# Products of constant tables into an unread PSUM bank, in TensorE's waits around the image DFT, the mode mixing and layer 1's first rows

## The chip, the cores and the metric

The kernel runs on one core of one Trainium2 chip, as one launch over a batch of eight images. The metric is device time in microseconds: 8206.11 us, the median of three runs (8202.25 to 8210.97). A single core has five engines that run side by side and meet through semaphores: TensorE (matrix products into PSUM), VectorE (DVE), ScalarE (ACT), GpSimd (POOL) and SyncE (SP), which only issues DMAs here.

## What is computed

The input is x, 8 images of 256x256 pixels with 64 channels in f32. Four layers follow one another, each in the form x + layer(group_norm(x)). The reference, cut to what matters:

```python
x = x + _L0_conv_ref(_gn(x), ...)    # wavelet filter bank, dense product, gelu
x = x + _L1_conv_ref(_gn(x), ...)    # spectral layer
x = x + _L2_conv_ref(_gn(x), codebook)   # nearest of 512 codes, looked up
x = x + _L3_conv_ref(_gn(x), ...)    # 3x3 convolution

def _L1_conv_ref(x, weights_real, weights_imag):
    x_ft = jnp.fft.rfft2(xc, norm='ortho')
    Wc = (weights_real + 1j * weights_imag).astype(jnp.complex64)
    out_modes = jnp.einsum('bixy,ioxy->boxy', x_ft[:, :, :modes, :modes], Wc)
    out_ft = out_ft.at[:, :, :modes, :modes].set(out_modes)
    y = jnp.fft.irfft2(out_ft, s=(h, w), norm='ortho')
```

Layer 1 is the one that the change is about: only 16x16 modes of the transform are kept (`modes` is 16), each is multiplied by a 64x64 complex matrix of its own, and the result is transformed back. As so few modes are kept, all transforms are products with small tables of cosines and sines.

## The kernel before

One image lives in SBUF at a time, as the tile X (128 partitions by 32768 f32 values). Each image passes five phases, and every phase ends with a barrier of all five engines (`barrier`, lines 325 to 333): an engine drains, adds one to `s_bar` and waits until all five have done so. The order on each engine is written out by hand; nothing is reordered. TensorE's program is `first(b)` (layers 0 and 1, lines 586 to 789) and `second(b)` (layers 2 and 3, with the next image's loading and filtering in between, lines 791 to 881). The last products of layer 2 and of the convolution are outside the change. Names and lines of what it touches, in TensorE's order:

- **Layer 0 with the row DFT** (`layer0_steps`, 646 to 662). 16 chunks of 4 blocks. For block m TensorE waits until DVE has formed the layer's output (`s_x1`) and transposes it (line 653), forms the products of a block two further on, and then the row DFT of the block before (`row_dft`, 631 to 644), for which DVE must have stored the low half of the transposed block (`s_xtl`). In the last chunk, whose calls have `last` set, the blocks m = 2 and 3 have no product of their own left. After it stands one more `row_dft` (line 677) and barrier 1.
- **Image DFT** (713 to 735). Nine steps g. Each has four transposes of 128x128 f32 (line 717), which ACT copies out of banks 0 and 1 (line 1050), and for the group before eight products of 64 columns in f32 (line 732). In step 1 the mean of the statistics is formed (line 552), in step 2 the variance (line 556): DVE first aggregates its measurements (line 1292), ACT takes the root (line 951). In step 6 stands `fold_sides(0)` (line 687), four products of 256 columns in f32, from which DVE makes the first half of the mode vectors (`mode_vectors`, 1432 to 1455).
- **Mode mixing** (737 to 750). `mix_modes(j)` (line 698) is 32 products of a 128x128 f16 weight matrix with 4 columns. Four of them run, then `fold_sides(1)`, then TensorE waits for the second half of the mode vectors (`s_dv`), mixes j = 4 and 5, turns half of the results (`turn_modes(0)`, line 709, 96 products of 64 columns in f32), mixes j = 6 and 7, waits for ACT's copies (line 1061, `s_oms`), turns the other half, and meets barrier 2. The weights come as eight DMAs of 1 MB from `mode_halves` (`fetch`, line 435): j = 0 to 3 during layer 0, j = 4 and 5 once the last transposes of the DFT are done, j = 6 and 7 once the buffers of j = 0 and 1 are free.
- **Column synthesis** (`columns_synthesis`, 753 to 759). Eight blocks of 32 products with 64 columns f16 (line 757), one PSUM bank each. ACT copies each block in f16 (line 1070) and DVE forms the low half (line 1478, `s_zl`). TensorE waits for all eight low halves (line 785).
- **Layer 1's rows** (`layer1_rows`, 761 to 779). 16 rows of 4 f32 products of 512 columns (line 769) and 24 f16 products (line 776). ACT and DVE empty four banks per row.

Bank 0 serves the layer 0 products, the transposes of the DFT and the first block of the synthesis. `conv_hi` and `score_hi` are f16 tables formed once at the start of the program and only read afterwards.

Of the kernel before, what the change touches and what calls it, by code (L numbers as in the profile page):

```python
# [36 lines left out]
def fused_layers(nc, x, dense, dense_bias, mix_low, mix_high, modes, codes, codes_t, conv, conv_bias,  # L37
# [4 lines left out]
    with ctx:  # L42
        def sb(name, shape, dt=F32):
            return ctx.enter_context(nc.sbuf_tensor(name, shape, dt))

        def sem(name):
            return ctx.enter_context(nc.semaphore(name))
# [19 lines left out]
        score_hi = sb("score_hi", [P, NCODE], F16)  # L67
# [4 lines left out]
        conv_hi = sb("conv_hi", [P, 6, P], F16)  # L72
# [15 lines left out]
        def bank(i, n=1):  # L88
            return PS[:, i * 512:(i + n) * 512]
# [7 lines left out]
        def modes_in(s, yh):  # L97

            return bank(4 + 2 * s + yh).rearrange("p (o y) -> p o y", y=8)
# [139 lines left out]
        s_zl = sem("column_synthesis_low_stored")  # L239
# [46 lines left out]
        def chunk_at(place):  # L286

            return (place + 1) * 2048 if not isinstance(place, int) else (place + 1) % CHUNKS * 2048
# [11 lines left out]
        def st_base(b, layer):  # L300
            return (b * 4 + layer) * NST
# [19 lines left out]
        def past(eng):  # L321

            eng.sem_inc(s_past, 1)  # L323

        def barrier(eng, b, n, drained=True):

            past(eng)
            if drained:
                eng.drain().then_inc(s_bar, 1)  # L329
            else:  # L330
                eng.sem_inc(s_bar, 1)
            eng.wait_ge(s_bar, (b * PHASES + n + 1) * ENGINES)
            past(eng)
# [134 lines left out]
        def _(pe):  # L468
# [72 lines left out]
            def turn(b, n):  # L541
# [5 lines left out]
                    t = pe.transpose(bank(4 + m % 2)[:, i * P:(i + 1) * P], res[m][:, i * P:(i + 1) * P], id32[:])  # L547
                t.then_inc(s_ct, 1)

            def mean(b, layer):  # L550
                pe.wait_ge(s_st, st_base(b, layer) + 1)
                pe.matmul(bank(7)[:, 0:1], grp[:], agg[:, 0:1], start=True, stop=True).then_inc(s_st, 1)
# [5 lines left out]
            def stats(b, layer):  # L558
                mean(b, layer)
                variance(b, layer)  # L560
# [25 lines left out]
            def first(b):  # L586
# [14 lines left out]
                for g in range(16):  # L601
# [3 lines left out]
                    for half in range(2):  # L605
                        for m in range(4):
                            t = pe.matmul(bank(2 + g % 2)[half * C:(half + 1) * C, m * P:(m + 1) * P],
                                          mbt[g % 2][:, m, half * C:(half + 1) * C], mixw[:, half, :],
                                          start=True, stop=True)
# [21 lines left out]
                def row_dft(c, m, u):  # L631

                    n = (b * CHUNKS + c) * 4 + m
                    pe.wait_ge(s_xtl, n + 3)
                    if m == 0:
                        pe.wait_ge(s_fac, b * CHUNKS + c + 1)
                    for kk in range(2):
                        at = (2 * m + kk) * 64
                        for j in range(2):
                            pe.matmul(bank(6 + u)[:, at:at + 64], x1t_hi[m % 2][:, 2 * kk + j, :], dfw[:, j, :],  # L640
                                      start=j == 0, stop=False, skip_group_check=True)
                            t = pe.matmul(bank(6 + u)[:, at:at + 32], x1t_lo[m % 2][:, 2 * kk + j, :],
                                          dfw[:, j, 0:32], start=False, stop=j == 1, skip_group_check=True)
                    t.then_inc(s_fa, 1)

                def layer0_steps(c, u, first, last):

                    for m in range(4):
                        n = (b * CHUNKS + c) * 4 + m
                        pe.wait_ge(s_x1, n + 1)  # L650
                        pe.wait_ge(s_xtl, n + 1)
                        for i in range(4):
                            t = pe.transpose(bank(4 + m % 2)[:, i * P:(i + 1) * P],
                                             x1b[m % 2][:, i * P:(i + 1) * P], id32[:])
                        t.then_inc(s_xt, 1)
                        if not (last and m >= 2):
                            at = chunk_at(c) + (m + 2) * 512 if m < 2 else chunk_at(c + 1) + (m - 2) * 512
                            product(n + 2, (m + 2) % 4, (at, (b * CHUNKS + c) * 2 + (m + 2) // 2), first and m < 2)
                        if m:
                            row_dft(c, m - 1, u)  # L660
                        elif not first:
                            row_dft(c - 1, 3, 1 - u)
# [11 lines left out]
                        layer0_steps(2 * c2 + u, u, False, False)  # L674
                layer0_steps(CHUNKS - 2, 0, False, False)
                layer0_steps(CHUNKS - 1, 1, False, True)
                row_dft(CHUNKS - 1, 3, 1)
                barrier(pe, b, 1)


                def fold_sides(half):

                    pe.wait_ge(s_bd, b * 2 + half + 1)
                    past(pe)
                    sides = both_dft.rearrange("p (y q n) -> p y q n", q=2, n=32)
                    for q in range(2):
                        t = pe.matmul(bank(6)[0:C, 256 * half:256 * half + 256], id32[:, q * C:(q + 1) * C], sides[:, :, q, :],
                                      start=q == 0, stop=q == 1)
                    t.then_inc(s_ff, 1)

                def mix_modes(j):

                    i = j % 6
                    loads = 2 if i < 2 else 1
                    pe.wait_ge(s_wld[i], (b * loads + j // 6 + 1) * 16)
                    for md in range(32):
                        k = j * 32 + md
                        t = pe.matmul(bank(2 + k // 128)[:, 4 * (k % 128):4 * (k % 128) + 4], WB[i][:, md],
                                      DV16[:, :, k:k + 1], start=True, stop=True)
                    t.then_inc(s_om, 1)  # L700

                def turn_modes(half):

                    pe.wait_ge(s_oms, b * 6 + 3 * half + 3)
                    past(pe)
                    for s, src in enumerate((om, om2)):
                        for y in range(8 * half, 8 * half + 8):
                            for k in range(3):
                                t = pe.matmul(modes_in(s, half)[32 * k:32 * k + 32, :, y % 8], src[:, y, :, :], fld[:],
                                              start=True, stop=True)  # L710
                    t.then_inc(s_ot, 1)

                for g in range(9):
# [15 lines left out]
                    for yy in range(2):  # L729
                        y = 2 * (g - 1) + yy  # L730
                        for part in range(2):
                            t = pe.matmul(bank(4 + y // 8)[:, (y % 8) * 64:(y % 8 + 1) * 64],
                                          aft[(g - 1) % 2][:, 2 * yy + part, :], dfh[:, ds(part, 2, 2), :],
                                          start=part == 0, stop=part == 1)
# [4 lines left out]
                for j in range(4):  # L739
                    mix_modes(j)  # L740
                fold_sides(1)
                pe.wait_ge(s_dv, b * 14 + 14)
                past(pe)
                mix_modes(4)
# [1 line left out]
                turn_modes(0)  # L746
                mix_modes(6)
                mix_modes(7)
                turn_modes(1)
                barrier(pe, b, 2)  # L750


# [29 lines left out]
                    columns_synthesis(g)  # L782
                pe.wait_ge(s_iw, 16 * (b + 1))
                pe.wait_ge(s_iy, b + 1)
                pe.wait_ge(s_zl, b * 8 + 8)
                past(pe)
                for m in range(16):
# [1041 lines left out]
```

## Time and profile before

| | us |
|---|---|
| median of 3 runs | 8206.11 |
| lowest and highest | 8202.25, 8210.97 |
| the profiled execution, device time | 8213.84 |
| its span, first to last instruction | 8212.0 |
| TensorE busy (share) | 7571.7 (92%) |
| TensorE weight loads busy | 3979.8 (48%) |
| DVE busy | 7073.5 (86%) |
| ACT busy | 5800.1 (71%) |
| POOL busy | 3275.8 (40%) |
| DMA, mean | 59 GB/s |

The times come from one profiled execution. TensorE's products are pipelined and their ends are modelled, so the distance between two starts is a better price for a product than its duration. The granted clock is the share of TensorE's full speed that the chip let it have: 1.00 is 2.4 GHz, 0.50 is 1.2 GHz, and values between them are stretches with both. An idle time ahead of an instruction is given in square brackets with what ended it; "issue" stands for nothing that the profile shows, and a q behind an engine's name for its instruction stream. L1050 is line 1050. A row on a stretch of time gives its start and end, its length, the busy time (and number of instructions) of TensorE's products, TensorE's weight loads, DVE, ACT and POOL, and then the granted clock, the busy share of the DMA engines and GB/s; a sum row adds the busy times of the stretches that were asked for together, ahead of it their total length.

### The profile page before, as it was taken

The numbers are of one execution on the slowest core, as the hardware profiler recorded it, in microseconds if no ns is written. First come the engines' busy times: TensorE is split into PE (matmuls) and PEld (weight loads), VectorE is DVE, ScalarE is ACT, GpSimd is POOL, SyncE is SP. The second block draws the span as 40 slices with busy tenths as digits, with TensorE's granted clock in tenths as the row PEclk, the third lists the DMA queues.
The fourth block names the chain that finished last, engine by engine and source line by source line (L and its number), as shares of the span: only waits on it lengthen the run. The fifth ranks groups of instructions, "written<-read, shape, count | busy, mean of one in ns | idle before, by whom it ended". The sixth has DMA issues, their size and how long they took to land. (4 is left out here: it accounts for less than half of the span.)

```text
span 8212.0 us, 209758 instructions
## 1 busy us (share of the span) xinstructions
PE 7571.7 (92%) x65648; PEld 3979.8 (48%) x65648; DVE 7073.5 (86%) x15707; ACT 5800.1 (71%) x10034; POOL 3275.8 (40%) x2964
## 2 busy tenths in 40 slices
PE   3889998899999999999999999999999899998999
PEld 2543456434564345633456334563355533565334
DVE  7879898798888988799887998879988799887984
ACT  3679747796478954689547994579945699467972
POOL 5424454244432444334443344424444244542430
PEclk6889999899999999899998999989999899998999
DMA  8100261002610035100451005410053100621002
GB/s 197 55 33 2 48 164 46 23 2 67 170 43 3 2 86 151 43 2 2 103 134 43 2 2 123 115 43 2 2 140 103 38 2 9 154 81 38 1 8 76
DMA packets 1039441, 483.26 MB, mean 59 GB/s; under 512 B 738944, under 2 KB 1004384, under 8 KB 1028192
## 3 DMA queue, kind: packets, MB, share of 16 engines
q1 hardware_dynamic: 1038432, 470.73, 21.7%
q8 instruction: 520, 8.52, 0.4%
q14 instruction: 489, 4.01, 0.2%
HBM read 295.29 MB, written 175.37 MB: 57 GB/s over the span
## 5 line engine op out<-in xcount | busy, mean ns | idle before, releaser
L813 PE MATMUL PS<-score_hi,R 64*128 64x512 f16 x8192 | 1578.0, 383 | 3.3 <-DVE negsharp L1528 3.1
L1095 ACT ACTIVATE SCR<-SCR,negsharp 128x512 fp8e4<-128x512 f32 x2048 | 1330.4, 711 | 0.0
L1095 ACT ACTIVATE SCR<-R,negsharp 128x512 fp8e4<-128x512 f32 x2048 | 1329.4, 710 | 0.1
L1528 DVE CUSTOM_DVE_ANT_0 R<-PS,SCR 128x512 f32<-128x512 f32 x2048 | 1319.6, 685 | 11.2 <-PE PS L813 6.1
L1528 DVE CUSTOM_DVE_ANT_0 SCR<-PS,SCR 128x512 f32<-128x512 f32 x2048 | 1319.6, 685 | 7.6 <-issue 4.5
L1682 POOL TENSOR_TENSOR R<-X,tiny 128x1024 f16<-128x1024 f32 x240 | 454.7, 1894 | 2084.3 <-PE PS L813 2084.3
L946 ACT ACTIVATE R<-PS 128x512 f32<-128x512 f32 x512 | 305.7, 597 | 1235.8 <-PE PS L547 1235.8
L513 PE MATMUL PS<-R,conv_hi 128*128 128x512 f16 x3072 | 1017.2, 385 | 48.6 <-POOL R L1629 48.6
L1159 DVE BATCH_NORM_STATS2 bnst<-X 128x6 f32<-128x512 f32 x1280 | 847.3, 686 | 14.4 <-ACT X L909 6.6
L843 PE MATMUL PS<-R,code_hi 128*64 128x512 fp8e4 x4096 | 827.1, 400 | 11.6 <-DVE X L1535 11.1
L813 PEld LDWEIGHTS PS<-score_hi,R 64*128 64x128 f16 x8192 | 400.7, 94 | 862.0 <-DVE negsharp L1528 415.3
L843 PE MATMUL PS<-R,code_lo 128*64 128x512 fp8e4 x4096 | 800.6, 387 | 0.0
L813 PE MATMUL PS<-score_lo,R 64*128 64x512 f16 x4096 | 783.0, 378 | 0.0
L829 PE MATMUL PS<-id,SCR 128*128 128x128 f32 x4096 | 680.4, 287 | 22.3 <-ACT SCR L1095 22.2
L1103 ACT ACTIVATE R<-PS 128x512 int32<-128x512 int32 x1024 | 610.2, 596 | 81.8 <-PE PS L829 10.9
L829 PEld LDWEIGHTS PS<-id,SCR 128*128 128x128 f32 x4096 | 431.3, 141 | 465.9 <-issue 436.4
L513 PE MATMUL PS<-R,conv_lo 128*128 128x512 f16 x1536 | 591.1, 385 | 0.0
L622 PE MATMUL PS<-X,dnf 128*128 (+1 forms) x1024 | 551.0, 620 | 29.2 <-ACT R L992 28.5
L1687 POOL TENSOR_TENSOR R<-SCR,R 128x1024 f16<-128x1024 f32 x240 | 513.2, 2138 | 62.7 <-POOL SCR L1683 62.7
L1657 POOL TENSOR_TENSOR SCR<-SCR 128x512 f16<-128x512 f32 x256 | 297.6, 1162 | 577.5 <-ACT SCR L996 577.5
L524 PE MATMUL PS<-R,conv_hi 64*64 64x512 f16 x3072 | 514.5, 385 | 0.0
L522 PE MATMUL PS<-R,conv_hi 64*64 64x512 f16 x3072 | 514.4, 385 | 0.0
(205 smaller groups left out, 16633.5 us busy)
## 6 DMA issues: line engine op xcount, KB each, us to landing
SCR<-x SPq DMA_DIRECT2D x450, 352.0 KB, 4.5
out<-R SPq DMA_DIRECT2D x256, 512.0 KB, 3.2
R<-mode_halves SPq DMA_DIRECT2D x48, 1024.0 KB, 4.9
row_bands<-SCR SPq DMA_DIRECT2D x120, 256.0 KB, 4.3
R<-row_bands SPq DMA_DIRECT2D x48, 512.0 KB, 5.4
SCR<-mode_halves SPq DMA_DIRECT2D x16, 1024.0 KB, 5.8
R<-x SPq DMA_DIRECT2D x30, 352.0 KB, 4.6
R<-modes SPq DMA_DIRECT2D x8, 1024.0 KB, 8.2
```

The costliest lines, as they stand in the source:

```text
L513: t = pe.matmul(dst, conv_both[w][0][:, tap, C * j:C * j + P], taken(src, u, slice(0, P), k0 + 1, count, tap, j), start=first and i == 0, ...
L522: pe.matmul(dsts[j][even], conv_both[w][1][C:P, tap, :], taken(src, u, slice(C, P), k0, count, tap, j), start=first[j] and i == 0, stop=la ...
L524: t = pe.matmul(dsts[j][odd], conv_both[w][1][0:C, tap, :], taken(src, u, slice(0, C), k0 + 2, count, tap, j), start=first[j] and i == 0, ...
L622: pe.matmul(bank(m), dnf[:], X[:, ds(at[0], 512)], start=True, stop=False, skip_group_check=True)
L813: t = pe.matmul(bank(2 * (k % 3) + q), left[c % 2][rows, pix], table[rows, :], start=i == 0, stop=i == 2)
L829: t = pe.transpose(bank(6)[:, at:at + P], OH[k % 3][t2], id32[:])
L843: t = pe.matmul(bank(7)[q * C:(q + 1) * C, :], table[:, part, :], ot[:, :, q, :, part], start=part == 0 and table is code_hi, stop=part == ...
L1095: act.activation(OH[k % 3][t2].bitcast(F8), sharp[(2 * k + t2) % 16], ACT.Exp, bias=negsharp[:, k % 8, t2:t2 + 1], scale=-1.0, saturate=Fa ...
L1103: act.activation(OTw[g % 4].bitcast(I32), bank(6).bitcast(I32), ACT.Copy).then_inc(s_tc, 1)
L1159: return dve.bn_stats(bnst[:, at:at + 6] if isinstance(at, int) else bnst[:, ds(at, 6)], src)
L1528: dve.tensor_tensor_reduce(sharp[(2 * k + t2) % 16], bank(2 * (k % 3) + t2), code_bias, -SHARP, FAR, ALU.add, ALU.min, negsharp[:, k % 8, ...
L1687: pool.tensor_tensor(XL[u], XN[u], XH[u], ALU.subtract).then_inc(s_xl, 1)
```

## The change

A helper `keep_clock(n)` issues n products of `conv_hi` (128x128) with `score_hi` (128x512), f16, into bank 0. Nobody reads them, and they raise no semaphore. It is called in seven places, all on TensorE: 4 products ahead of the last block's transposes in layer 0, 4 ahead of the last `row_dft`, 5 ahead of barrier 1, 7 behind `fold_sides(1)`, 5 ahead of `turn_modes(1)`, 8 ahead of barrier 2, and 4 behind the column synthesis. The last of these stands behind a new wait for the first low half of the synthesis, `s_zl` at `b * 8 + 1`. That is 37 products an image. No other engine's program changes.

```diff
--- before.py
+++ after.py
@@ -547,6 +547,11 @@
                     t = pe.transpose(bank(4 + m % 2)[:, i * P:(i + 1) * P], res[m][:, i * P:(i + 1) * P], id32[:])
                 t.then_inc(s_ct, 1)
 
+            def keep_clock(n):
+
+                for _ in range(n):
+                    pe.matmul(bank(0), conv_hi[:, 0, :], score_hi[:], start=True, stop=True)
+
             def mean(b, layer):
                 pe.wait_ge(s_st, st_base(b, layer) + 1)
                 pe.matmul(bank(7)[:, 0:1], grp[:], agg[:, 0:1], start=True, stop=True).then_inc(s_st, 1)
@@ -647,6 +652,8 @@
 
                     for m in range(4):
                         n = (b * CHUNKS + c) * 4 + m
+                        if last and m == 3:
+                            keep_clock(4)
                         pe.wait_ge(s_x1, n + 1)
                         pe.wait_ge(s_xtl, n + 1)
                         for i in range(4):
@@ -674,7 +681,9 @@
                         layer0_steps(2 * c2 + u, u, False, False)
                 layer0_steps(CHUNKS - 2, 0, False, False)
                 layer0_steps(CHUNKS - 1, 1, False, True)
+                keep_clock(4)
                 row_dft(CHUNKS - 1, 3, 1)
+                keep_clock(5)
                 barrier(pe, b, 1)
 
 
@@ -739,6 +748,7 @@
                 for j in range(4):
                     mix_modes(j)
                 fold_sides(1)
+                keep_clock(7)
                 pe.wait_ge(s_dv, b * 14 + 14)
                 past(pe)
                 mix_modes(4)
@@ -746,7 +756,9 @@
                 turn_modes(0)
                 mix_modes(6)
                 mix_modes(7)
+                keep_clock(5)
                 turn_modes(1)
+                keep_clock(8)
                 barrier(pe, b, 2)
 
 
@@ -782,6 +794,9 @@
                     columns_synthesis(g)
                 pe.wait_ge(s_iw, 16 * (b + 1))
                 pe.wait_ge(s_iy, b + 1)
+                pe.wait_ge(s_zl, b * 8 + 1)
+                past(pe)
+                keep_clock(4)
                 pe.wait_ge(s_zl, b * 8 + 8)
                 past(pe)
                 for m in range(16):
```

## Rows read from the trace of the kernel before

**Rows 1.** Page, 40 slices of the span: granted TensorE clock in tenths
```profile
PEclk6889999899999999899998999989999899998999
```

**Rows 2.** Stretches, busy us by engine, then granted clock; last: eight DFTs
```profile
1420.00:1423.70 3.70, 3.27 (x41) 2.35 (x38) 3.70 (x9) 3.12 (x6) 0.00 (x0) 1.00 0.03 9
1428.11:1451.31 23.20, 23.20 (x105) 21.33 (x105) 6.36 (x19) 6.26 (x10) 0.00 (x0) 0.50 0.09 28
...
sum 164.53, PE 164.07 PEld 150.74 DVE 50.85 ACT 50.09 POOL 0.00; mean PE 20.51 PEld 18.84 DVE 6.36 ACT 6.26 POOL 0.00
```

**Rows 3.** TensorE in time order, second image: start, duration, line, tiles, [idle before]
```profile
1426.47 0.20 PE L640 MATMUL PS<-dfw,SCR 128*128 128x64 f16 x1 [1.09 <-DVE SCR L1386]
...
1428.11 1.97 PE L717 MATMUL PS<-id,SCR 128*128 128x128 f32 x8 [1.25 <-DVEq L329]
...
1459.24 1.85 PE L698 MATMUL PS<-SCR 128*128 128x4 f16 x64 [2.43 <-DVE SCR L1455]
...
1468.11 3.57 PE L709 MATMUL PS<-fld,SCR 128*32 128x64 f32 x96 [1.66 <-ACT SCR L1061]
1473.90 2.96 PE L757 MATMUL PS<-idh,SCR 96*32 96x64 f16 x136 [2.23 <-DVEq L329]
1477.70 3.39 PE L757 MATMUL PS<-idh,SCR 96*32 96x64 f16 x120 [0.84 <-issue]
```

**Rows 4.** TensorE in time order, third image, where the clock had risen
```profile
2449.00 1.08 PE L687 MATMUL PS<-SCR,id 128*64 128x256 f32 x4
2450.01 1.10 PE L732 MATMUL PS<-dfh,SCR 128*128 128x64 f32 x8
2450.95 0.65 PE L717 MATMUL PS<-id,SCR 128*128 128x128 f32 x4
2451.43 1.96 PE L732 MATMUL PS<-dfh,SCR 128*128 128x64 f32 x16
```

**Rows 5.** Stretches of the third image, columns as in rows 2
```profile
2447.70:2453.22 5.52, 5.52 (x44) 4.86 (x44) 2.23 (x8) 1.79 (x3) 0.00 (x0) 1.00 0.15 21
2453.22:2456.69 3.47, 3.47 (x130) 3.44 (x129) 0.69 (x1) 0.00 (x0) 0.00 (x0) 1.00 0.93 392
...
2458.00:2464.70 6.70, 4.50 (x142) 4.51 (x145) 1.73 (x6) 0.28 (x2) 0.00 (x0) 0.50 0.81 334
```

**Rows 6.** TensorE in time order, start of the first image's conv
```profile
960.99 0.63 PE L513 MATMUL PS<-R,conv_lo 128*128 128x512 f16 x1
961.41 1.06 PE L513 MATMUL PS<-R,conv_hi 128*128 128x512 f16 x2
...
965.46 0.38 PE L513 MATMUL PS<-R,conv_lo 128*128 128x512 f16 x1
965.68 0.60 PE L513 MATMUL PS<-R,conv_hi 128*128 128x512 f16 x2
```

**Rows 7.** All engines in time order, second image, start of the DFT
```profile
1428.12 1.89 DVE L1292 BATCH_NORM_AGGREGATE agg<-bnst 128x2 f32<-128x384 f32 x1 [0.34 <-DVEq L329]
...
1433.97 1.28 ACT L951 ACT_TABLE_LOAD   x1
```

**Rows 8.** Stretches: fold waits; turnings; synthesis to rows; rows 1 and 2
```profile
sum 31.79, PE 12.33 PEld 4.67 DVE 18.77 ACT 7.27 POOL 0.00; mean PE 1.54 PEld 0.58 DVE 2.35 ACT 0.91 POOL 0.00
...
470.47:473.33 2.86, 2.86 (x96) 2.62 (x96) 0.00 (x0) 0.00 (x0) 0.00 (x0) 0.66 0.03 6
...
sum 56.18, PE 56.15 PEld 53.09 DVE 0.00 ACT 0.00 POOL 0.00; mean PE 3.51 PEld 3.32 DVE 0.00 ACT 0.00 POOL 0.00
...
sum 71.76, PE 55.03 PEld 52.03 DVE 43.88 ACT 37.88 POOL 4.22; mean PE 6.88 PEld 6.50 DVE 5.49 ACT 4.74 POOL 0.53
...
483.93:489.29 5.36, 5.36 (x57) 2.41 (x57) 2.51 (x6) 2.48 (x6) 0.00 (x0) 1.00 0.00 0
...
sum 56.58, PE 56.57 PEld 23.36 DVE 20.08 ACT 19.86 POOL 0.00; mean PE 7.07 PEld 2.92 DVE 2.51 ACT 2.48 POOL 0.00
```

**Rows 9.** Stretch of the second image, DMA share and GB/s last
```profile
1456.00:1460.00 4.00, 1.57 (x31) 0.79 (x30) 1.92 (x6) 0.43 (x2) 0.00 (x0) 0.50 0.96 391
```

## Prediction

> **What bounds the kernel now.** I read the page first: beside its span of 8212.0 us, the row of the granted TensorE clock, mostly 9 tenths and never steadily full [rows 1]. The next view was the granted clock in stretches of time around one dip, and then TensorE's order of work there. Three stages lie one behind the other, each closed by a barrier of all engines: the image DFT, the mode mixing, layer 1's rows with the column synthesis ahead of them. The reader is to see in the rows of the second image that its whole DFT, 23.20 us, runs at a granted clock of 0.50, the 1.2 GHz level, although TensorE is busy in all of it [rows 2]. The clock was at 1.00, the 2.4 GHz level, in layer 0 up to 1423.70 [rows 2]; it fell over three short waits of TensorE: one ahead of the last transposes, 1.09 us ahead of the last row DFT and 1.25 us at the barrier [rows 3]. Over all eight images the DFT takes 164.53 us [rows 2]. TensorE is what the DFT waits for: DVE and ACT are busy for 6 us each of its 20 [rows 2]. So here the clock, and not only the work, sets the time. The same products at the 2.4 GHz level stand in the third image, whose clock rose during its DFT [rows 4, 5].
>
> The change adds products only. Each is 128x512 f16 and has two prices by the conv stage's products of that shape: the row of one and the row of two differ by 0.43 us at the low clock (1.06 less 0.63) and by 0.22 at the high one (0.60 less 0.38) [rows 6]. At these prices the groups of 4, 5, 7 and 8 take 0.9, 1.1, 1.5 and 1.8 us at the high clock, 1.7, 2.2, 3.0 and 3.4 at the low one. No wait or DMA is moved; the one added wait, for the first low half of the column synthesis, is a wait that TensorE would reach anyway a few instructions later, and nothing but its own products is queued behind it. Bank 0 is free in each place. Nobody reads the products, so what they cost is only how late they make TensorE.
>
> **1. Image DFT.** Ahead of it stand 4 products in the wait for the last transposes, 4 in that of 1.09 us for the last row DFT, and 5 at the barrier, in a wait of 1.25 us [rows 3]. At the high clock 0.9 us fits in the first two; 1.1 us and the drain behind it about fill the third, so I charge 0.1 us an image there, -0.8 us in all (bounds 0 and 0.3 an image). I expect the clock to come into the DFT at 2.4 GHz and to stay, for in the third image the DFT, once raised, was granted 1.00 from 2447.70 to its end and the mixing behind it too [rows 5]. Price at that clock: a group's transposes 0.48 us (2450.95 to 2451.43), its products 0.94 (2450.01 to 2450.95), the fold 1.01 (2449.00 to 2450.01) [rows 4]. Eight groups are 3.8 + 7.5 us, the fold 1.0, the mean and variance products about 0.5. Then what is late next: DVE's aggregation of the statistics takes 1.89 us from the barrier [rows 7], and behind two groups' transposes (0.96 us) TensorE waits some 0.95 for it, which the low clock hides today. ACT loads a table for 1.28 us behind its third copy [rows 7]; the fourth copy then comes about when TensorE wants it, which I allow 0.3 for. Sum 14.1 us an image (bounds 13.7, without that stall, and the 18.5 that an image reaches today with its last quarter at the high clock). 164.5 - 8 x 14.1 = **51.7 us gained**, the main term.
>
> The Trainium skill speaks against this: "TensorE: Matmul & The Clock Gate", Part 4, says that TensorE does not come to its full clock in transposes; half of the DFT's instructions are transposes. The trace of the third image, granted 1.00 over DFT work with transposes in it, does not agree so far, but that stretch is 5.5 us long and holds the fold; by the page the sum would be that of rival A below.
>
> **2. Mode mixing.** A mixing product has 4 columns and costs the same at either clock: 128 of them took 3.47 us at 1.00 [rows 5]. By the third image the clock falls in or right behind them: it is 0.50 from 2458.00 on [rows 5]. So the first products of the change that run cold are probably the 7 behind the second fold. From that fold to the next mixing the eight images take 31.79 us [rows 8], 3.97 each, of which 2.43 is the wait for DVE [rows 3]. If the clock holds, it is 3.5; if it falls behind the fold, 1.0 for the fold and 3.0 for the 7 products give 4.1; if before it, about 4.9. I take 4.4: 31.8 - 8 x 4.4 = **3.4 us lost**. But I expect those 7 products, which follow the fold without a pause, to bring the clock up for the turning of the modes. Sixteen turnings take 56.18 us now [rows 8]. At 0.50 one takes some 3.6. The first image's second one took 2.86 at a mean of 0.66 [rows 8]: 0.32 of it, 0.92 us, at the high clock, so that at 37 ns each 52 of its 96 products fell in the other 1.94, and 44 in 0.92: 21 ns each, 2.0 us a turning. I take 2.3, as some begin cold: 56.2 - 16 x 2.3 = **19.4 us gained** (bounds 24 and 0). The 5 products lie in the wait of 1.66 ahead of the second turning and the 8 in the 2.23 at the barrier [rows 3]: hidden when warm (1.1, 1.8), 0.5 and 1.3 us late when cold. The next bound is the transfer of the last 4 MB of mode halves, issued once the last transposes are done: at 391 GB/s [rows 9] 10.7 us, and ahead of it an estimated 1.3 us. Last transposes 11.9 us into the DFT put its end at 23.9; the third megabyte is wanted at 14.1 + 3.5 + 4.4 + 1.8 + 2.3 = 26.1. It stays hidden, by 2.2 us.
>
> **3. Column synthesis and the first rows.** From the barrier to the first row the images take 71.76 us [rows 8], 9.0 each. Half of it is the low clock; but there is also a gap of 0.84 us in which TensorE waited for nothing that the profile shows, 3.80 us after the start (1473.90 to 1477.70) [rows 3], which I leave in place. Behind it four of the eight blocks remain: 0.4 for the first one's products, 0.6 for ACT's copy, four times 0.69 for DVE (43.88 us of DVE over 64 blocks [rows 8]): 3.8 + 0.4 + 0.6 + 2.8 = 7.6; I take 7.8. 71.8 - 8 x 7.8 = **9.4 us gained** (bounds 0 and 16). The 4 products fit in the 1.6 us or more for which the low halves are late. The first two rows take 56.58 us over the images, 5.36 where the granted clock was 1.00 [rows 8]. I take 5.5: 56.6 - 8 x 5.5 = **12.6 us gained** (bounds 0 and 13.7).
>
> **Sum.** -0.8 + 51.7 - 3.4 + 19.4 + 9.4 + 12.6 = 88.9 us. Of the profiled execution's 8213.84 us that leaves 8125; that execution is 7.7 us above the median of 8206.11, so against the median it is **8117 us**. The stages behind (scores, conv) are the same instructions, and move as a block.
>
> **Rivals.**
> A. The clock comes into the DFT at the high level and falls in it again, since there are 0.95 us of waiting and transposes at its start. Against: [rows 5]. For: in the second image transposes and small products fill TensorE for 23 us and never raise the clock [rows 2]. The DFT then keeps most of its 164.5 us (I leave it 8 of the 51.7); the rest stands: 88.9 - 44 = 45, **8161 us**.
> B. The DFT gains, but the clock stays down behind the mixing and each later group of products runs cold and sticks out of its wait: 0.6 (of 7), 0.5 (of 5), 1.3 (of 8) and 0.1 us (of 4), 2.5 an image, 20 us. 51.7 - 0.8 - 20 = 31, **8175 us**. For: 0.50 from 2458.00 for 6.7 us [rows 5].
> C. Slower than before. The clock falls at every place as it does now, since the added products only fill part of each wait. Then 4, 4 and 5 products at 0.43 us need 1.7, 1.7 and 2.2 where about 1.3 (the wait and the tail of the product before it) is free: 0.4 + 0.4 + 0.9 us, and with B's 2.5 it is 4.2 an image: 34 us, **8240 us**. It decides as soon as the granted clock at the first of the three waits is 0.50: above 0.3 us per product the groups no longer fit. Against: the layer 0 work right before them is granted full speed in today's run.
> D. No change that can be measured: A and B together, the DFT gaining 8 us and the later groups costing 20. 8 - 0.8 - 20 = -13, **8219 us**. It needs the clock to be lost at the DFT's start and again behind the mixing, so it is rarer than either.
>
> **Chances.** Forecast 0.66, A 0.12, B 0.10, D 0.04, C 0.08. A measurement of this kernel tells about 0.2%, 16 us, from no change. Faster 0.88 (forecast, A, B), same 0.04 (D), slower 0.08 (C). The range goes down to 8100, with the better bounds of the turning, the DFT and the synthesis (5 + 3 + 7 us and some), and up to 8175, past A and to B; what is left out is C, D and half of B, under 2 in 10.
>
> **What would show it.** In the changed kernel's profile: the DFT stretch at a clock of 1.00 and 14 us (A: 0.50 to 0.65 and 18 or more); a gap ahead of the mean product of nearly 1 us, ended by DVE; the 7 products at 0.43 us each and the turnings near 2.1 us; the first row 2.7 us long in every image; the barrier ahead of the DFT released by DVE, not by TensorE. The forecast is wrong if the granted clock is 0.50 when the DFT begins, or if TensorE is the last engine at the two barriers by more than some tenths of a us.

## The result, and the profile after it

| | before | after |
|---|---|---|
| median of 4 runs, us | 8206.94 | 8132.02 |
| lowest and highest | 8202.25, 8210.97 | 8131.04, 8133.75 |
| the profiled execution, its span | 8213.84, 8212.0 | 8133.75, 8131.8 |
| TensorE busy | 7571.7 | 7539.2 |

The changed kernel takes 0.9912 of the time before [0.9901, 0.9924]: it is 74.9 us faster. The forecast was 8117 us, 89 us faster, with a range of 8100 to 8175. The range holds the result; the forecast gain was 14 us too large. The profiled spans differ by 80.2 us, and the stages below are read from those two executions.

The page's row of the granted clock, which answers to [rows 1], is now full but for the start:

```profile
PEclk6899999999999999999999999999999999999999
```

The stretches of time of the changed kernel, read as [rows 2] and [rows 8]. In this order: the eight image DFTs, the second folds with the wait behind them, the sixteen turnings, the synthesis up to the first row, and the first two rows.

```profile
431.43:444.78 13.35, 12.69 (x104) 11.84 (x105) 6.20 (x19) 6.04 (x10) 0.00 (x0) 1.00 0.04 6
1420.57:1435.33 14.76, 12.76 (x104) 11.87 (x105) 6.07 (x19) 6.04 (x10) 0.00 (x0) 1.00 0.03 11
...
3407.14:3425.37 18.23, 16.00 (x104) 14.65 (x105) 6.06 (x19) 6.04 (x10) 0.00 (x0) 0.81 0.11 41
...
7380.21:7393.43 13.22, 12.72 (x104) 11.87 (x105) 6.07 (x19) 6.04 (x10) 0.00 (x0) 1.00 0.05 7
sum 123.03, PE 109.20 PEld 101.66 DVE 48.70 ACT 48.33 POOL 0.00; mean PE 13.65 PEld 12.71 DVE 6.09 ACT 6.04 POOL 0.00
...
sum 35.23, PE 34.76 PEld 12.78 DVE 18.77 ACT 7.30 POOL 0.00; mean PE 4.34 PEld 1.60 DVE 2.35 ACT 0.91 POOL 0.00
...
sum 44.81, PE 38.19 PEld 35.66 DVE 0.00 ACT 0.00 POOL 0.00; mean PE 2.39 PEld 2.23 DVE 0.00 ACT 0.00 POOL 0.00
...
sum 55.86, PE 39.62 PEld 31.77 DVE 39.75 ACT 33.04 POOL 4.22; mean PE 4.95 PEld 3.97 DVE 4.97 ACT 4.13 POOL 0.53
...
sum 42.83, PE 42.82 PEld 19.27 DVE 20.07 ACT 19.86 POOL 0.00; mean PE 5.35 PEld 2.41 DVE 2.51 ACT 2.48 POOL 0.00
```

The first numbers of the sums, set against those of before:

| over 8 images, us | before | after | gain | forecast |
|---|---|---|---|---|
| last row DFT to first transposes | 11.65 | 13.89 | -2.2 | -0.8 |
| image DFT | 164.53 | 123.03 | 41.5 | 51.7 |
| second fold to next mixing | 31.79 | 35.23 | -3.4 | -3.4 |
| 16 turnings | 56.18 | 44.81 | 11.4 | 19.4 |
| synthesis to first row | 71.76 | 55.86 | 15.9 | 9.4 |
| first two rows | 56.58 | 42.83 | 13.8 | 12.6 |

The first line is the distance from the start of the row DFT's last 64-column product to the start of the first transposes, read in TensorE's rows of every image. The gains add up to 77 of the 80.2 us; the 13 rows of layer 1 that follow the first two take 278.8 us in both. So the gain stands in the stages that it was forecast for. Two terms fall short, by 10.2 and 8.0 us, and the synthesis makes up for 6.5 of them. (An f32 product stands twice in TensorE's rows: the four products that the program issues at line 732 for a group are eight rows, the 48 of a turning are 96. Counts of products in this text are counts of rows.) TensorE in time order, the second image, shows the places where they fall short (columns as in [rows 3]):

```profile
1418.87 1.24 PE L553 MATMUL PS<-score_hi,conv_hi 128*128 128x512 f16 x5
1420.57 1.16 PE L726 MATMUL PS<-id,SCR 128*128 128x128 f32 x8 [0.46 <-PEq L329]
1422.23 0.38 PE L557 MATMUL PS<-agg,grp 128*128 128x1 f32 x2 [0.50 <-DVE agg L1307]
...
1431.13 1.05 PE L696 MATMUL PS<-SCR,id 128*64 128x256 f32 x4 [1.49 <-DVE SCR L1440]
...
1440.71 2.29 PE L553 MATMUL PS<-score_hi,conv_hi 128*128 128x512 f16 x7
1443.21 1.84 PE L707 MATMUL PS<-SCR 128*128 128x4 f16 x64 [0.21 <-DVE SCR L1470]
1444.98 1.76 PE L718 MATMUL PS<-fld,SCR 128*32 128x64 f32 x82
1447.63 0.49 PE L718 MATMUL PS<-fld,SCR 128*32 128x64 f32 x14 [0.90 <-issue]
...
1455.78 2.91 PE L769 MATMUL PS<-idh,SCR 96*32 96x64 f16 x194 [0.39 <-DVEq L329]
1460.41 1.07 PE L769 MATMUL PS<-idh,SCR 96*32 96x64 f16 x62 [1.71 <-issue]
```

The 23.20 us of this DFT [rows 2] are 14.76 now, all at a granted clock of 1.00. But ahead of the first fold (line 696, before 687) TensorE waits 1.49 us for DVE's copy of the image DFT (line 1440, before 1425). What DVE did meanwhile, in time order:

```profile
1427.25 0.16 DVE L1434 TENSOR_SCALAR moved<-PS 128x1 f32<-128x1 f32 x1
1430.30 0.69 DVE L1440 COPY SCR<-PS 128x512 f32<-128x512 f32 x1 [2.89 <-issue]
```

DVE stood still for 2.89 us and waited for nothing that the profile shows. Between these two instructions ends the body of DVE's loop over the images: `first(b + 1)` is its last part, `second(b)` its first. The same gap stands in images 2 to 7, 2.88 to 3.12 us each. In images 1 and 8 DVE's program doesn't jump back at this place; they have no such gap, and their DFTs take 13.35 and 13.22 us. The kernel before shows 3.60 us at this place, ended by TensorE's products at line 732:

```profile
1440.29 0.69 DVE L1425 COPY SCR<-PS 128x512 f32<-128x512 f32 x1 [3.60 <-PE PS L732]
```

There TensorE was late, with 3.60 and 3.61 us in images 1 and 8 too, and whatever DVE does at the jump was covered. In image 4 of the changed kernel TensorE's wait is 1.72 us, and the clock is lost in it: the two stretches are from the start of the DFT to the wait, and from the fold to the end.

```profile
3407.14:3417.00 9.86, 8.56 (x72) 8.17 (x72) 3.14 (x10) 5.44 (x9) 0.00 (x0) 1.00 0.01 3
3418.40:3425.37 6.97, 6.97 (x31) 6.15 (x30) 2.23 (x8) 0.60 (x1) 0.00 (x0) 0.50 0.27 102
```

In images 3 and 7 the clock still was at 1.00 when the wait ended, and fell some 2 us later:

```profile
2412.32:2424.90 12.58, 10.40 (x84) 9.51 (x85) 4.56 (x14) 5.45 (x9) 0.00 (x0) 1.00 0.01 3
2425.10:2429.13 4.03, 4.03 (x21) 4.03 (x21) 1.31 (x6) 0.60 (x1) 0.00 (x0) 0.50 0.43 140
```

In images 2, 5 and 6 it was held in spite of waits of 1.49 to 1.71 us.

### The profile page after: what moved, and what is told of

Same layout as the page of the kernel before. It is cut to its first block and busy times, and to the rows that moved or that the text cites. A ratio compares the mean times of both kernels' runs of the same rounds, so it can differ in the third digit from the quotient of the medians.

```text
span 8131.8 us, 210358 instructions
## 1 busy us (share of the span) xinstructions
PE 7539.2 (93%) x65944; PEld 3905.6 (48%) x65944; DVE 7069.9 (87%) x15707; ACT 5793.4 (71%) x10034; POOL 3274.2 (40%) x2964
## 5 line engine op out<-in xcount | busy, mean ns | idle before, releaser
L513 PE MATMUL PS<-R,conv_hi 128*128 128x512 f16 x3072 | 1016.7, 385 | 48.7 <-POOL R L1644 48.7
```

What stands on the lines that cost most here:

```text
L513: t = pe.matmul(dst, conv_both[w][0][:, tap, C * j:C * j + P], taken(src, u, slice(0, P), k0 + 1, count, tap, j), start=first and i == 0, ...
```

## Experiments

The theory after the result: the added products keep TensorE's clock up, and the DFT's shortfall is DVE's jump back of its loop, by its own length and by the clock that is lost in the wait or just behind it. Rivals: the gain comes from something else that the added instructions shift; the clock falls in the DFT by itself, at the statistics or in the transposes (A). All ratios are against the kernel before, run on the same chip. The chips differ a little: the kernel before takes 8209.10 us on that of the first four experiments, 8202.68 on that of the next four and 8206.81 on that of the last two.

**Only the groups ahead of the DFT** (e1_front). 4, 4 and 5 stay:

```diff
@@ mixing and synthesis
                 fold_sides(1)
-                keep_clock(7)
...
-                keep_clock(5)
                 turn_modes(1)
-                keep_clock(8)
                 barrier(pe, b, 2)
...
-                pe.wait_ge(s_zl, b * 8 + 1)
-                past(pe)
-                keep_clock(4)
```

> Only the three groups ahead of the image DFT (4, 4 and 5 products). If the granted clock is what the change gains by, this keeps the DFT's part alone: the eight DFTs take about 123 us as in the changed kernel instead of 164.5, the barrier costs 0.3 us an image, the column synthesis and the first two rows stay near their 71.8 and 56.6 us. 8207 - 41 + 2 = 8168 us (8160 to 8176), and what it gains and what the other four groups gain alone add up to the whole change's 75 us. Rival, that the groups depend on each other (the clock behind the DFT needs the DFT to be at full clock, and the other way round): the two parts add up to less than 60 us.

Measured: 8160.37 us (8156.07 to 8164.99), ratio 0.9940 [0.9923, 0.9956]. The eight DFTs take 129.24 us, 6 more than in the whole change, with the clock lost in five of them; the sixteen turnings take 54.04, close to their old 56.18; the first two rows 53.27, against 56.58. The synthesis was expected to stay near its 71.8 us and did not:

```profile
sum 58.71, PE 42.72 PEld 40.55 DVE 41.60 ACT 35.97 POOL 4.22; mean PE 5.34 PEld 5.07 DVE 5.20 ACT 4.50 POOL 0.53
```

13 of the 15.9 us that the whole change gains there come without any product behind the DFT.

**Only the groups behind the DFT** (e2_back). 7, 5, 8 and 4 stay:

```diff
@@ layer 0's last chunk
-                        if last and m == 3:
-                            keep_clock(4)
...
-                keep_clock(4)
                 row_dft(CHUNKS - 1, 3, 1)
-                keep_clock(5)
                 barrier(pe, b, 1)
```

> Only the four groups behind the image DFT (7, 5, 8 and 4 products). Theory of the clock: the DFTs stay at 155 to 165 us, the waits behind the second fold cost 3 us in all, the 16 turnings gain some 11 us, the synthesis 16, the first rows 14: 8207 - 37 = 8170 us (8162 to 8180). Theory on the gaps of TensorE without a releaser (instructions that are not there yet): 13 products fewer stand ahead of the turnings, so the gaps move 13 products later: from behind the 82nd to behind the 95th of the first turning, and from behind the 194th to behind some 207th of the synthesis. Rival, that the gaps are set by time or by the weights' DMA: they stay where they are.

Measured: 8169.83 us (8156.41 to 8172.25), ratio 0.9946 [0.9930, 0.9963]. The DFTs take 164.10 us, as before, and the synthesis 56.66. So the DFT's gain belongs to the 13 products ahead of it, and to nothing behind. The medians of the two parts lie 48.7 and 39.3 us below that of before, 88.0 together, where 75 were expected: each part works by itself, and they overlap by 13 us, as the synthesis gains 13 us in the one and 15 in the other. The TensorE rows of the second image tell something else:

```profile
1456.61 1.99 PE L714 MATMUL PS<-fld,SCR 128*32 128x64 f32 x96
1458.53 0.47 PE L703 MATMUL PS<-SCR,R 128*128 128x4 f16 x12
1460.11 1.53 PE L703 MATMUL PS<-SCR,R 128*128 128x4 f16 x52 [1.11 <-issue]
...
1468.72 3.25 PE L765 MATMUL PS<-idh,SCR 96*32 96x64 f16 x220 [0.39 <-DVEq L329]
1473.35 0.69 PE L765 MATMUL PS<-idh,SCR 96*32 96x64 f16 x36 [1.37 <-issue]
```

The gap that stood behind 82 of the turning's 96 products now stands behind the turning and 12 mixing products: 14 + 12 = 26 products later. The one in the synthesis has moved from the 194th to the 220th product, by 26 as well. The edit takes 13 products out of the loop's body and 13 out of the copy of `first` that stands ahead of the loop, 26 in all. I had expected a shift by 13. The other experiments bear the count out. This is the gap in the synthesis of images 2 to 8, wherever an image has one, with the products that each kernel has more or fewer ahead of it than the changed kernel:

| kernel | in the copy ahead of the loop | in the body, up to the gap | gap expected behind | seen behind |
|---|---|---|---|---|
| changed, e3_narrow, e4_jump, e5_jump_later | 0 | 0 | 194 | 194 |
| e1_front | -24 | -20 | 238 | 238 (image 8 alone) |
| e2_back | -13 | -13 | 220 | 220 |
| e6_later_4 | -1 | -1 | 196 | 196 |
| e7_conv_too | -1 | -1 + 14 | 182 | 182 |
| e9_best | 0 | 14 | 180 | 180 |
| e10_fold_4 | -3 | -3 + 14 | 186 | 186 |

A gap that is so exactly tied to the number of instructions ahead of it sits at a place of the instruction stream, not at an operation.

**The same 37 instructions, 4 columns wide** (e3_narrow). If the clock is the cause, the DFT must fall back; if shifted instructions are, nothing changes:

```diff
-                    pe.matmul(bank(0), conv_hi[:, 0, :], score_hi[:], start=True, stop=True)
+                    pe.matmul(bank(0)[:, 0:4], conv_hi[:, 0, :], score_hi[:, 0:4], start=True, stop=True)
```

> All seven groups, each product with 4 columns instead of 512: as many instructions in the same places, but hardly any work. Theory of the clock: the granted clock falls at the same places as before the change, and nothing is gained: 8207 us (8200 to 8213), DFTs about 160 to 165 us. Rival, that the gain is from the instructions themselves (where the stream of instructions is cut, or TensorE staying awake by any instruction): the time is that of the changed kernel, 8132.

Measured: 8195.55 us over 10 runs (8179.16 to 8204.51), ratio 0.9981 [0.9972, 0.9991]. The stretches of the eight DFTs, the first and the sum:

```profile
431.90:455.15 23.25, 23.19 (x105) 21.31 (x105) 6.36 (x19) 6.26 (x10) 0.00 (x0) 0.50 0.09 26
...
sum 164.44, PE 164.37 PEld 151.21 DVE 50.78 ACT 50.11 POOL 0.00; mean PE 20.55 PEld 18.90 DVE 6.35 ACT 6.26 POOL 0.00
```

164.44 us against 164.53 before: the DFT's gain is the clock. The 13.5 us that are left of the gain were not expected by either theory. They stand in the synthesis (60.24 us against 71.76) and the first rows (47.59 against 56.58), less 5.4 us that the turnings lose. So of the 29.7 us that the changed kernel gains in these two stages 20.5 come also with products that do hardly any work, and only the other 9.2 ask for their work. The gap is behind the 82nd product of the turning here too, where it was in the changed kernel:

```profile
1458.03 3.00 PE L718 MATMUL PS<-fld,SCR 128*32 128x64 f32 x82
1461.84 0.49 PE L718 MATMUL PS<-fld,SCR 128*32 128x64 f32 x14 [0.81 <-issue]
...
1471.64 6.65 PE L769 MATMUL PS<-idh,SCR 96*32 96x64 f16 x256 [1.92 <-DVEq L329]
```

and the synthesis, slow as it is in this image (6.65 us for its products), has none. In all three of these experiments the gap that the kernel before has behind the 136th product of the synthesis is gone from there, and in all three the synthesis is faster. That fits gaps that moved with the instructions and the clock that follows them; no run isolates it.

**DVE's DFT steps ahead of its jump** (e4_jump). The copy, the first mode vectors and the second copy go from the start of `second` to the end of `first`, with the same order of DVE's instructions. Only the jump moves:

```diff
@@ DVE, end of first(b)
                 dve.tensor_scalar(shift, mg, -1.0, None, ALU.mult)
+                store_image_dft(b, 0)
+                mode_vectors(b, 0)
+                store_image_dft(b, 1)
@@ DVE, start of second(b)
-                store_image_dft(0)
-                mode_vectors(0)
-                store_image_dft(1)
                 mixed_sum(0)
                 mode_vectors(b, 1)
```

> The changed kernel, with DVE's two copies of the image DFT and the first half of the mode vectors moved from the start of the loop's body to its end, so that DVE's jump back lies behind them; the order of DVE's work is the same. Theory: in images 2 to 7 the fold waits up to 2 us for DVE, which is late by the 2.9 us of its jump, and in three of these images the clock falls in that wait. Then every DFT takes the 13.3 us of images 1 and 8, 107 us in all instead of 123, and the kernel 8132 - 16 = 8116 us (8112 to 8120), with no DFT below a granted clock of 0.95. Rival, that DVE is late by its own chain of statistics and the clock falls by itself at the DFT's start: the DFTs stay at 120 us or more and the time at 8128 to 8134.

Measured: 8146.38 us (8144.81 to 8147.94), ratio 0.9923 [0.9907, 0.9940]. The DFTs are what the theory said, all at a granted clock of 1.00; the time isn't. First the stretches of the DFTs, then those of the second folds:

```profile
1419.86:1433.08 13.22, 12.72 (x104) 11.86 (x105) 6.07 (x19) 6.04 (x10) 0.00 (x0) 1.00 0.06 11
...
sum 105.83, PE 101.75 PEld 94.88 DVE 48.60 ACT 48.37 POOL 0.00; mean PE 12.72 PEld 11.86 DVE 6.07 ACT 6.05 POOL 0.00
...
sum 60.11, PE 37.50 PEld 12.73 DVE 18.22 ACT 7.30 POOL 0.00; mean PE 4.69 PEld 1.59 DVE 2.28 ACT 0.91 POOL 0.00
```

The DFTs take 17.2 us less than in the changed kernel, and the stretches behind the second fold 24.9 more. DVE in time order, second image, and the stretch around it with the DMA share and GB/s last:

```profile
1439.28 0.42 DVE L1472 SCALAR_TENSOR_TENSOR SCR<-PS,SCR 128x256 f32<-128x256 f32 x1 [5.31 <-issue]
...
1444.39 0.29 DVE L1364 CAST SCR<-SCR 128x256 f16<-128x256 f32 x1 [3.55 <-issue]
...
1439.00:1442.00 3.00, 2.62 (x7) 0.61 (x5) 1.53 (x5) 0.53 (x2) 0.00 (x0) 0.50 1.02 431
```

DVE now stands still for 5.31 us at the jump, where in the changed kernel it waits 3.10 us for ACT anyway, and, five instructions on, for 3.55 more. Both gaps are in images 2 to 7 (4.77 to 5.42 and 3.25 to 3.55 us) and in neither of images 1 and 8. The jump falls into the transfer of the mode halves, for which the DMA engines are full (431 GB/s). Among the DMA queues of the changed kernel's page stands one for instructions (packets, MB, share):

```profile
q8 instruction: 521, 8.54, 0.4%
```

So the likely reading is that the jump fetches instructions through busy DMA engines; the rows don't show which packets DVE waited for.

**The jump behind that transfer** (e5_jump_later). Also `mixed_sum(0)` and the second mode vectors ahead of the jump:

```diff
@@ DVE, end of first(b)
                 store_image_dft(b, 1)
+                mixed_sum(b, 0)
+                mode_vectors(b, 1)
```

> As e4_jump, but the first sum of the mixed modes and the second half of the mode vectors too stand ahead of DVE's jump, which then lies in a wait of some 5.8 us for ACT, mostly behind the 4 MB of mode halves. Theory: e4's DFTs were cured (106 us in all) but its jump and the instructions behind it had to be fetched through the same DMA engines as the mode halves (5.3 and 3.6 us of DVE without a releaser), which made the waits behind the second fold 60 us instead of 35. Then here the DFTs stay at 106 us and these waits at 35: 16 us below the changed kernel of the same chip, about 8116. Rival, that the waits in e4 came from the order of DVE's work against ACT's: they stay above 50 us in all and the time near 8146.

Measured: 8125.01 us (8118.02 to 8128.41), ratio 0.9898 [0.9882, 0.9915], 13 us under the changed kernel on the same chip (below), where 16 were expected. The DFTs stay at 106.01 us, and the waits behind the second fold are back at 35.34. DVE's first instruction behind the jump:

```profile
1449.00 1.28 DVE L1483 TENSOR_TENSOR SCR<-PS,SCR 32x512 f16<-32x512 f32 x2 [6.71 <-ACT SCR L1080]
```

Its 6.71 us end with ACT's copy: the jump is inside a wait that DVE had anyway. In this execution three second turnings run cold, and the turnings take back 7 us: 49.81 us for the sixteen, against 42.65 in the changed kernel's on this chip.

**4 products instead of 5 at the barrier** (e6_later_4), on that kernel, since TensorE is last there (0.46 us at the barrier, released by its own queue):

```diff
                 row_dft(CHUNKS - 1, 3, 1)
-                keep_clock(5)
+                keep_clock(4)
                 barrier(pe, b, 1)
```

> As e5_jump_later, with 4 products instead of 5 ahead of the barrier before the DFT. Theory: with 5 TensorE is the last at this barrier by 0.28 us an image; 4 take that away (0.22 us an image, 2 us in all) and still hold the clock: 2 us less than e5, DFTs at 13.2 us and the clock at 1.00 in all of them. Rival, that the fifth product is what holds the clock: one or more DFTs at 0.5 to 0.9 and 3 us or more longer each, 5 to 20 us slower than e5.

Measured: 8133.41 us (8122.26 to 8137.34), ratio 0.9907 [0.9890, 0.9923]; 2 us less than the kernel above were expected. The barrier stretch falls from 13.80 us to 12.11. But the DFTs take 127.64 us instead of 106.01, four of the eight with a clock below 0.80:

```profile
4393.18:4412.84 19.66, 18.95 (x105) 17.41 (x106) 6.28 (x19) 6.15 (x10) 0.00 (x0) 0.65 0.05 8
```

The clock is at 1.00 when each of these DFTs begins, and falls 2.6 to 4.6 us later in images 3 and 5 to 8. By these stretches the fifth product costs 0.2 us an image (1.7 us by 8) and holds 2.7 (21.6 by 8). The medians differ by 8.4 us only, their ranges overlap, and the turnings of this execution are 7 us better (42.56 us), so its worth is read from the stage and not shown by the time.

**The same, and 14 products ahead of the convolution** (e7_conv_too), in TensorE's 6.10 us wait for POOL:

```diff
@@ TensorE, right ahead of the convolution
+                keep_clock(14)
```

> As e6_later_4, with 14 more products in the wait of 6.1 us ahead of the convolution, whose first 9 products take 0.43 us each at the low clock. Theory: the same mechanism works there: the first nine take 0.22 us, 1.9 us an image sooner; up to 15 us in all if TensorE is what the start of the convolution waits for. Rival, that the start of the convolution is paced by POOL and DVE: the nine products are faster and the time is that of e6, within 3 us.

Measured: 8117.92 us (8114.23 to 8118.50), ratio 0.9893 [0.9876, 0.9909], a median 15.5 us under that of the kernel without them. The profiled executions differ by 23.1 us: 9.3 are the DFTs (118.37 us; the clock was lost in images 1, 5 and 6 here), ahead of which both kernels have the same products, and 14 the convolution. From its first product to the next image's first transposes (to the end, for the last image) the eight stretches sum to this without the 14 products, in e5_jump_later, and with them, in e9_best below:

```profile
sum 2241.82, PE 2150.67 PEld 1191.99 DVE 1866.91 ACT 930.76 POOL 1048.15; mean PE 268.83 PEld 149.00 DVE 233.36 ACT 116.35 POOL 131.02
...
sum 2226.30, PE 2134.58 PEld 1187.30 DVE 1867.15 ACT 930.05 POOL 1040.71; mean PE 266.82 PEld 148.41 DVE 233.39 ACT 116.26 POOL 130.09
```

The nine profiles without them show 2238.0 to 2241.8 us there, the three with them 2226.3 to 2227.7: they are worth 10 to 15.5 us, and the theory had up to 15.

**The changed kernel once more** (e8_after_again), on the chip of the last three:

> The changed kernel as it is, beside the others on their chip, so that they are compared with it directly: 8132 us (8126 to 8140); its DFTs near 123 us in all, with the clock lost in some of images 2 to 7 and which of them differing from one execution to the next.

Measured: 8138.26 us (8134.99 to 8140.39), ratio 0.9918 [0.9901, 0.9934]; DFTs 124.54 us. The clock was lost in images 3, 5, 6 and 7 here, in 3, 4 and 7 in the first profile. Which image is hit is not fixed by the program.

**All that helped** (e9_best): DVE's later jump, 5 products at the barrier, 14 ahead of the convolution.

> As e5_jump_later (5 products ahead of the barrier again), with the 14 products ahead of the convolution. Theory: the DFTs are at 106 us again instead of the 118 that e7 with its 4 products had, and the rest is e7: 8118 - 12 + 2 = 8108 us (8102 to 8114), lower than both kernels of the comparison and than e5 by 12 us or more. Rival, that the 14 products gain nothing and e7 lay below e6 only because it lost the clock in fewer DFTs: e5's 8125 us.

Measured: 8110.06 us (8109.52 to 8111.73), ratio 0.9881 [0.9864, 0.9897], the fastest with the next one. The sum of its DFTs, and TensorE in time order at the first convolution:

```profile
sum 106.00, PE 101.71 PEld 94.87 DVE 48.81 ACT 48.34 POOL 0.00; mean PE 12.71 PEld 11.86 DVE 6.10 ACT 6.04 POOL 0.00
...
944.63 5.56 PE L553 MATMUL PS<-score_hi,conv_hi 128*128 128x512 f16 x14
...
951.23 0.60 PE L513 MATMUL PS<-R,conv_hi 128*128 128x512 f16 x2
```

The convolution's pair of products costs 0.60 us at its start, where it cost 1.06 [rows 6]. All second turnings but the first image's take 1.99 us or less here; in the execution of the kernel without the 14 products three took some 3.5. That may be chance of the clock.

**4 instead of 7 products behind the second fold** (e10_fold_4), on that kernel, since the 7 run cold and fill the wait to the brim:

```diff
                 fold_sides(1)
-                keep_clock(7)
+                keep_clock(4)
```

> As e9_best, with 4 products instead of 7 behind the second fold. One side: the 7 run cold at 0.43 us and stick out of the wait for DVE; 4 need 1.7 us and fit, so the waits behind the second fold take 30 to 32 us over the images instead of 35, and the kernel is 3 us faster. The other side: the 7 bring the clock up for the turning of the modes; with 4 it comes up later, the first turning takes 3.5 us instead of its 3.1 to 3.6 and some of the second 3.6 instead of 2.0, so that the two turnings take 5 to 10 us more and the kernel is 2 to 7 us slower.

Measured: 8109.22 us (8108.23 to 8112.70), ratio 0.9879 [0.9862, 0.9895]: the same time. The waits give 2.0 us (35.28 against 37.24; 30 to 32 were expected), and the turnings take 5.5 (48.96 against 43.51). Between 4 and 7 nothing can be told apart. The first image's DFT, with the same 5 products ahead of it, lost the clock for a while:

```profile
433.24:448.18 14.94, 14.18 (x104) 13.33 (x105) 6.30 (x19) 6.05 (x10) 0.00 (x0) 0.89 0.03 7
```

Its program up to this place is that of e9_best, where this DFT kept a clock of 1.00. So 5 products make the loss rare and do not rule it out.

## Why the prediction was right, and where it missed

**What bounds, right.** In the DFT it was the clock: with the same instructions of 4 columns it took 164.44 us. The two levels and the prices at them were read rightly, and the terms of the fold (35.23 us, forecast 35.2) and of the first two rows (42.83, forecast 44) came out. For the rows the number is better founded than the cause: with products of 4 columns they take 47.59 us.

**Image DFT, mis-sized: 15.4 us an image, forecast 14.1.** Two errors of opposite sign. Without the wait for DVE the DFT takes 13.22 us, since TensorE waits only 0.50 us for the aggregation, where I had 0.95, and none for the fourth copy: 7 us too dear over eight images. And the step "then what is late next" stopped at the aggregation. It missed that DVE comes late at the first fold, by its jump back. Against the 106.01 us of the kernel with the later jump the changed kernel has 17.0 us more: 9.6 of idle time (123.03 less 109.20, against 106.01 less 101.75) and 7.4 of TensorE's busy time, 109.20 against 101.75, from the clock lost in images 3, 4 and 7. The bound of 18.5 us an image covered it.

**Turnings, mis-sized: 44.81 us, forecast 36.8.** The price was right: a turning at the high level takes 1.99 us, worked out as 2.0. TensorE's busy time of 38.19 us is 1.4 above the forecast, for those that begin cold. The other 6.6 us are gaps marked issue, the length less the busy time of six first turnings. Two of these stretches, and one at a clock of 0.57 that has no gap:

```profile
454.19:457.97 3.78, 2.12 (x99) 1.87 (x97) 0.00 (x0) 0.00 (x0) 0.00 (x0) 1.00 0.21 85
1444.98:1448.06 3.08, 2.18 (x99) 1.93 (x97) 0.00 (x0) 0.00 (x0) 0.00 (x0) 1.00 0.12 48
2439.35:2442.55 3.20, 3.20 (x100) 3.11 (x97) 0.00 (x0) 0.00 (x0) 0.00 (x0) 0.57 0.02 5
```

I had such a gap in my hands, 0.84 us in the synthesis [rows 3], and left it "in place". It isn't bound to the synthesis but to a count of instructions. A likely reading is that small products use up instructions faster than they come. No run shows this: the gap is missing where the turning was slow (images 3 and 4), but the kernel with 4 columns has it, 0.81 us, in a turning at 37 ns a product.

**Synthesis, better than forecast: 7.0 us an image, not 7.8, and not for its reason.** The forecast left the gap in place. In the second image it doubled to 1.71 us, but it stands behind 194 of the products instead of 136, so fewer blocks remain behind it. And the gain was put down to products that hold the clock over the barrier ahead of the synthesis; without any of them, and with TensorE waiting there for 2.2 us as before, the synthesis took 58.71 us and not 71.76. That this term came out, and made up for 6.5 of the 18.2 us that the DFT and the turnings were short, is luck. Why the synthesis is faster in every kernel of these experiments stays open; that no gap stands behind its 136th product any more is what they have in common.

**The barrier, wrong in its releaser.** I expected DVE to release it. The row at 1420.57 names TensorE's own queue. The stretch costs 2.2 us more, not 0.8, and that is well spent: with one product less the DFTs lost 21.6 us in one profile and 12.4 in another.

**The rivals.** A, the clock falling again in the DFT, happened in three of the eight images, later than it expected: in the wait for DVE at the fold or up to 2 us behind it. With 4 products at the barrier it fell within 4.6 us of the DFT's start, as A has it. With 5, and without the wait at the fold, 31 of the 32 DFTs of four kernels held 1.00 over the 13.2 us of statistics and transposes. The Trainium skill, "TensorE: Matmul & The Clock Gate", Part 4, has TensorE not come to its full clock in transposes; the runs don't agree as far as holding it goes: 32 of the DFT's 105 products are transposes, and with the clock up at its start it was held through them in those 31 DFTs. B's half was seen: the 7 products behind the fold start cold (3.0 us for them in the kernel with the later jump), but the turnings recover, so that its 20 us were not lost. C needed a granted clock of 0.50 at the first of the three waits; in the second image it was 1.00 from 1413.00 to 1420.50 us. D needed A and B together.

## What to carry to other kernels

Where TensorE falls to its low clock over waits of 1 to 2 us ahead of a stage that it bounds, a few products that nobody reads hold it, mostly if not always, and a product too many is cheaper than one too few (0.2 against 1.5 to 2.7 us an image in the stage that it served). When a stage gets faster by a third, walk through every wait of the other engines in it at the new speed, their loops' jumps included, and move a jump to where its engine waits anyway and the DMA engines are idle. Gaps marked issue belong to the count of instructions ahead of them, so any edit moves them; a gain beside one should be tried with the same number of instructions that do less: of the 29.7 us in the synthesis and the first rows 20.5 came that way.

## What the runs showed that was not expected

- At the jump back of its loop over the images DVE stands still for 2.88 to 3.12 us, and for 5.31 plus 3.55 us when the DMA engines are at 431 GB/s.
- TensorE has gaps at fixed places of its instruction stream (1.02 to 1.71 us in the changed kernel's synthesis). They moved by as many products as were taken out or added ahead of them, in six kernels.
- The synthesis got 13 us faster over eight images by an edit ahead of the DFT that does not touch it.
- The same program lost the clock in the DFTs of different images from one execution to the next: images 3, 4 and 7 in one, 3, 5, 6 and 7 in another.
